# Gated linear attention on one core: k projected in pairs of heads over the full array, its sum on ACT, POOL and PE, and four PSUM slots in the product phase

## The chip, the cores and the metric

One Trainium2 chip, one core of it. The metric is the device time of one execution in microseconds (us).

## What is computed

The input x (4, 512, 128) is normalised to xn. A gate branch (two layers of windowed softmax attention with a gated feed-forward part) gives g = silu(...). A linear-attention branch gives s, and the output is x + s * g. The change touches the linear branch alone:

```python
q = (x @ Wq).reshape(b, s, h, dh)          # h = 64 heads, dh = 64, x is xn
k = (x @ Wk).reshape(b, s, h, dh)
v = (x @ Wv).reshape(b, s, h, dh)
q = relu(q) * SCALE
k = relu(k)
kv = einsum('bsid,bsjd->bsdj', k, v)       # i = j: sums over the heads
out = einsum('bsid,bsdj->bsij', q, kv)
q_norm = einsum('bsid,bsd->bsi', q, k.sum(axis=2))
out = out / (q_norm[..., None] + EPS)
return out.reshape(b, s, h * h) @ Wo + bo
```

Index i of the second operand of kv is summed alone, so kv[d, j] = (sum of k over the heads)[d] * v[j, d]. The kernel uses this: it needs k only as the sum over 64 heads, called k_sum.

## The kernel before

The engines are PE (TensorE, matmuls), ACT (ScalarE), DVE (VectorE), POOL (GpSimd) and SP, which issues DMAs. `gate_branch` runs first. `linear_branch` follows and works in turns of 256 tokens: t = 0 to 7, and a last turn that only finishes. The order on each engine is written out by hand; engines meet through counting semaphores. `filled[kind]` says that PE has filled a PSUM slot, `taken[kind]` that another engine has emptied it.

The 256 tokens of a turn lie as two halves h of 128 columns. A projection unit (`project`, L1376 to L1384) handles 8 heads: for each head three passes of 16-bit parts (high by high, high by low, low by high), for each pass one matmul per half h, 64 weight columns by 128 tokens, the halves going to partitions 0 to 63 and 64 to 127 of PSUM. That is 48 matmuls that each use half of the array's columns. A turn has 8 units each of k, q and v.

A turn t on PE has three phases.
- Product phase: eight groups of two product units (L1398, kind "out", turn t - 1's q and v) and one k unit of turn t. A product unit is 16 fp32 matmuls, 64 rows by 64 columns. The records count a fp32 matmul twice, so a pair of units shows as x64. The even k units have kind "k", the odd ones "late_k".
- q phase: 8 units, and v phase: 8 units. Between them stand the four pieces of `project_out` (L1412, 64 records each), which multiply turn t - 1's result by Wo. They come after q1, q5, v1 and v5 and add up in PSUM banks 6 and 7.

PSUM has 8 banks; a slot is two of them. All units of a turn go round three slots (`slot_of`: place in the list modulo 3), and the fourth pair of banks is kept for the output y. A unit may start when the slot's last user has been taken (`slot_free`). Since k's places in the list are 2, 5, 8, ..., every k unit falls in slot 2, and in turn 0, which has no products, all k units go through that one slot.

Who empties the slots:
- product units: DVE. Two small operations on the denominator (L1332, L1335) and one that divides and stores (L1343).
- "k" units: DVE, with max(., 0) added into k_acc (L1313, L1316). "late_k" units: ACT, with relu (L1278) into rows of v_s that the products no longer need; each waits for such a product unit.
- q: ACT (L1285). v: DVE, times k_sum (L1324), into v_s.

POOL adds the five partial sums (L1226, four additions), folds the eight heads of the result (L1243, L1246) and writes k_sum and its copy in a column of v_s (L1250). `scale_v` waits for that (ksum_ready). The first product unit waits for q7 and v7 to be taken. After piece 3 of `project_out`, ACT scales y (L1292), POOL adds the bias, multiplies by the gate and adds x (L1257 to L1263), and SP stores.

Of the kernel before, what the change touches and what calls it, by code (L numbers as in the profile page):

```python
# [16 lines left out]
P = 128  # L17
# [20 lines left out]
CT = 64  # L38
# [1079 lines left out]
def linear_branch(nc, keep, x, wo, bo, out):  # L1118

    xn_t, gate, psum = (keep[n] for n in ("xn_t", "gate", "psum"))  # L1120
# [4 lines left out]
    NP = NG // 2  # L1125
# [9 lines left out]
    PER = {"k": NP, "late_k": NG - NP, "q": NG, "v": NG, "out": NO}  # L1135
    WEIGHT = {"q": 0, "k": 1, "late_k": 1, "v": 2}
# [6 lines left out]
    with ExitStack() as ctx:  # L1143
# [3 lines left out]
        def sem(name):  # L1147
# [8 lines left out]
        k_acc = sb("k_acc", [P, GH, WT])  # L1156
# [5 lines left out]

        late_rows = [(CT * (n % 2) + WT // 8 * (n // 2), WT // 8) for n in range(NG - NP)]
        late = [v_s[:, first:first + rows, :].rearrange("p s c -> p (s c)")[:, 0:GH * WT].rearrange("p (n s) -> p n s", s=WT)
                for first, rows in late_rows]
        late_acc = late[0]
# [5 lines left out]
        late_added, tree_step, ksum_ready = sem("late_added"), sem("tree_step"), sem("ksum_ready")  # L1172
# [12 lines left out]
        def slot(kind, g):  # L1185
            first = 2 * slot_of(kind, g)
            return psum[:, first:first + 2, :].rearrange("p a c -> p (a c)")

        def by_head(kind, g):

            return slot(kind, g).rearrange("p (n s) -> p n s", s=WT)

# [26 lines left out]
        def _(pool):  # L1219
            pool.wait_ge(wo_in, 3 * 16)  # L1220

            def add_late(t, place, part):

                if place:
                    pool.wait_ge(late_added, nth(t, NP, place - 1))
                nc.gpsimd.tensor_tensor(late_acc, late_acc, part, ALU.add).then_inc(late_added, 1)  # L1226

            def add_all_late(t):

                pool.wait_ge(taken["late_k"], done("late_k", t, 1))  # L1230
                add_late(t, 0, late[1])
                pool.wait_ge(taken["late_k"], done("late_k", t, 2))
                add_late(t, 1, late[2])
                pool.wait_ge(taken["k"], done("k", t, NP - 1))
                add_late(t, 2, k_acc[:, :, :])
                pool.wait_ge(taken["late_k"], done("late_k", t, 3))
                add_late(t, 3, late[3])

            def sum_heads(t):

                pool.wait_ge(late_added, nth(t, NP, NP - 1))
                for k, n in enumerate((4, 2)):
                    nc.gpsimd.tensor_tensor(late_acc[:, 0:n, :], late_acc[:, 0:n, :], late_acc[:, n:2 * n, :], ALU.add) \  # L1243
                        .then_inc(tree_step, 1)
                    pool.wait_ge(tree_step, nth(t, 3, k))
                nc.gpsimd.tensor_tensor(k_sum[:, :], late_acc[:, 0, :], late_acc[:, 1, :], ALU.add).then_inc(tree_step, 1)  # L1246
                pool.wait_ge(tree_step, nth(t, 3, 2))
                if t:
                    pool.wait_ge(filled["out"], done("out", t, NO - 1))
                nc.gpsimd.tensor_copy(v_s[:, :, LD:LD + 1], k_sum[:, :].unsqueeze(2)).then_inc(ksum_ready, 1)  # L1250
# [22 lines left out]
        def _(act):  # L1273
            def take_late_k(t, n):
                act.wait_ge(filled["late_k"], done("late_k", t, n))
                if t:
                    act.wait_ge(filled["out"], done("out", t, 4 * n + 3))
                nc.scalar.activation(late[n], by_head("late_k", n), ACT.Relu) \  # L1278
                    .then_inc(taken["late_k"], 1)
# [15 lines left out]
            for t in range(TURNS + 1):  # L1295
                for n in range(NG):
                    if n % 2 and t < TURNS:
                        take_late_k(t, n // 2)
                if t < TURNS:
                    for g in range(NG):  # L1300
                        take_q(t, g)
                if t:
                    take_y(t - 1)

        @block.vector
        def _(dve):
# [176 lines left out]
```

## Time and profile before

| | us |
|---|---|
| median of 3 runs | 991.07 (990.74 to 997.94) |
| the profiled execution | 991.09 |
| its span | 989.3 |

The page's "busy" is the time in which an engine executes. "Idle before, releaser" is how long an engine waited and for what. In the timeline each row has start, duration, engine, line, operation, shapes, count and, in brackets, the wait before it. The ends of matmuls are modelled, so distances are read from start to start.

### The profile page before, as it was taken

To read this page: it belongs to the slowest core of one execution; us is meant where nothing else is said; L and a number is where in the kernel's file an instruction comes from. 1 tells how busy PE (TensorE), PEld (TensorE's weight loads), DVE (VectorE), ACT (ScalarE), POOL (GpSimd) and SP (SyncE) were. 2 spreads that over 40 slices of the span, in tenths; PEclk is the share of its full clock that TensorE was granted. 3 is DMA by queue.
4 is the path that set the end of the run, shared out by engine and by line. 5 is a ranking of instruction groups with operands and counts; after the bars stand their busy time and mean duration, and the time that the engine had idled before them with its cause. 6 is when DMAs were issued, how large, how long until landed. Compare 5 with 4: busy or idle time off the path is not lost.

```text
span 989.3 us, 41263 instructions
## 1 busy us (share of the span) xinstructions
PE 861.3 (87%) x19080; PEld 672.3 (68%) x19080; DVE 586.3 (59%) x987; ACT 406.2 (41%) x945; POOL 361.8 (37%) x480
## 2 busy tenths in 40 slices
PE   2687989999599999876799989989899998999976
PEld 0344555555355555534788989889899898898966
DVE  7768779888588787633075281662725727348171
ACT  1267677877388888633312113022130221312200
POOL 6466656575367675200404023040140401403100
PEclk9589999999799999978799999999999999999999
DMA  7004100000000000004400000000000000000000
GB/s 218 1 1 185 73 2 2 1 2 1 1 2 1 2 2 2 2 0 85 101 5 4 3 16 4 14 4 4 15 4 14 5 3 15 4 10 8 4 9 7
DMA packets 12540, 20.67 MB, mean 21 GB/s; under 512 B 3236, under 2 KB 11216, under 8 KB 11728
## 3 DMA queue, kind: packets, MB, share of 16 engines
q1 hardware_dynamic: 12368, 18.03, 6.2%
q8 instruction: 150, 2.46, 1.0%
q14 instruction: 22, 0.18, 0.1%
HBM read 16.98 MB, written 1.05 MB: 18 GB/s over the span
## 4 chain that ended last, share of the span: by engine, by line
PE 44%; DVE 7%; issue 2%; ACT 0%; POOL 0%; POOLq 0%; DVEq 0%
PE psum L1383 27%; PE psum L1412 12%; PE psum L1398 5%; DVE k_acc L1316 2%; DVE o_s L1343 2%; DVE v_s L1324 1%; DVE k_acc L1313 1%; DVE recip L1335 1%; DVE denom L1332 1%; ACT v_s L1278 0%; POOLq L1143 0%; POOL y_sb L1259 0%; POOL y_sb L1257 0%; ACT y_sb L1292 0%; DVEq L1323 0%
## 5 line engine op out<-in xcount | busy, mean ns | idle before, releaser
L1383 PE MATMUL psum<-xn_t,lin_w 128*64 128x128 f16 x9216 | 281.7, 221 | 17.5 <-DVE k_acc L1316 6.8
L1383 PEld LDWEIGHTS psum<-xn_t,lin_w 128*64 128x64 f16 x9216 | 265.1, 111 | 29.1 <-DVE k_acc L1316 9.0
L1324 DVE TENSOR_TENSOR v_s<-psum,k_sum 128x1024 f32<-128x1024 f32 x64 | 78.4, 1225 | 214.8 <-PE psum L1383 209.9
L1226 POOL TENSOR_TENSOR v_s<-v_s 128x1024 f32<-128x1024 f32 x24 | 56.8, 2368 | 189.2 <-ACT v_s L1278 141.0
L1412 PE MATMUL psum<-wo_sb,o_s 64*128 64x128 f32 x2048 | 122.1, 275 | 1.6 <-DVE o_s L1343 1.6
L1412 PEld LDWEIGHTS psum<-wo_sb,o_s 64*128 64x128 f32 x2048 | 116.6, 188 | 4.3 <-issue 1.7
L1278 ACT ACTIVATE v_s<-psum 128x1024 f32<-128x1024 f32 x32 | 32.8, 1025 | 207.6 <-PE psum L1383 207.6
L529 ACT ACTIVATE prob<-psum,negmax,rn 128x128 f32<-128x128 f32 x256 | 113.2, 464 | 4.1 <-POOL negmax L410 2.7
L1398 PE MATMUL psum<-v_s,q_s 64*64 64x65 f32 x4096 | 85.3, 223 | 27.4 <-DVE v_s L1324 11.9
L1398 PEld LDWEIGHTS psum<-v_s,q_s 64*64 64x64 f32 x4096 | 71.6, 134 | 39.0 <-DVE v_s L1324 12.9
L1285 ACT ACTIVATE q_s<-psum 128x1024 f32<-128x1024 f32 x64 | 65.6, 1025 | 76.1 <-PE psum L1383 76.1
L1343 DVE TENSOR_TENSOR o_s<-psum,recip 128x512 f32<-128x512 f32 x128 | 88.5, 691 | 4.4
L1257 POOL TENSOR_TENSOR y_sb<-y_sb,bo_sb 128x256 f32<-128x256 f32 x8 | 5.8, 730 | 233.0 <-ACT y_sb L1292 233.0
L419 POOL TENSOR_TENSOR prob<-prob,rinv 128x512 f32<-128x512 f32 x64 | 65.5, 1041 | 36.0 <-DVE rinv L740 35.8
L905 PE MATMUL psum<-wqkv_sb,res 128*64 128x512 f32 x256 | 68.1, 656 | 9.6 <-ACT qk_sq L512 7.6
L1292 ACT ACTIVATE y_sb<-psum,w_scale 128x256 f32<-128x256 f32 x8 | 3.8, 476 | 139.7 <-PE psum L1412 139.7
L986 PEld LDWEIGHTS psum<-p_t,v_tok 128*64 128x64 f32 (+1 forms) x1024 | 35.7, 140 | 33.2 <-issue 24.4
L529 ACT ACTIVATION_READ_ACCUMULATOR prob<-psum,negmax,rn 128x1 f32 x256 | 54.1, 211 | 0.0
L1043 PE MATMUL psum<-h2n,w_sb 128*128 128x512 f32 (+1 forms) x96 | 47.0, 627 | 7.4 <-issue 5.0
L702 DVE TENSOR_REDUCE smax<-psum 128x8 f32<-128x1024 f32 x32 | 39.1, 1221 | 23.6 <-PE psum L947 23.6
L430 POOL TENSOR_TENSOR gate<-gate,qk_sin 128x1024 f32<-128x1024 f32 x22 | 52.0, 2363 | 1.6 <-DVE qk_sin L726 1.6
L986 PE MATMUL psum<-p_t,v_tok 128*64 128x64 f32 (+1 forms) x1024 | 37.4, 225 | 14.6 <-ACT p_t L500 12.5
(144 smaller groups left out, 1237.8 us busy)
## 6 DMA issues: line engine op xcount, KB each, us to landing
wo_sb<-in_L_attn_Wo SPq DMA_DIRECT2D x2, 2048.0 KB, 18.0
lin_w<-in_L_attn_Wq SPq DMA_DIRECT2D x1, 2048.0 KB, 8.2
lin_w<-in_L_attn_Wk SPq DMA_DIRECT2D x1, 2048.0 KB, 13.4
lin_w<-in_L_attn_Wv SPq DMA_DIRECT2D x1, 2048.0 KB, 17.8
wqkv_sb<-in_L_ffn_wqkv SPq DMA_DIRECT2D x2, 768.0 KB, 5.2
lin_w<-in_L_attn_x SPq DMA_DIRECT2D x2, 512.0 KB, 6.1
lin_w<-rotary SPq DMA_DIRECT2D x1, 1024.0 KB, 7.2
x_back<-in_L_attn_x SPq DMA_DIRECT2D x8, 128.0 KB, 2.1
```

Of the source, the lines that this page charges most:

```text
L419: nc.gpsimd.tensor_tensor(prob[:, heads, :], prob[:, heads, :], rinv[:, heads].unsqueeze(2).broadcast_to([P, FH // 2, 2 * WIN]), ALU.mult) ...
L430: nc.gpsimd.tensor_tensor(rot_of(n), rot_of(n), qk_sin[:, :, :].rearrange("p h d -> p (h d)"), ALU.add).then_inc(sum_ready, 1)
L529: e = nc.scalar.activation(prob[:, h, :], psum[:, S_BANK + half, i * 2 * WIN:(i + 1) * 2 * WIN], ACT.Exp, bias=negmax[:, h:h + 1], scale=r ...
L905: last = nc.tensor.matmul(psum[b * HALF:(b + 1) * HALF, QK_BANK + a, :], res[:, 2 * pair + b, w * WIN:(w + 1) * WIN], wqkv[:, layer, a * I ...
L986: last = nc.tensor.matmul(psum[r * HALF:(r + 1) * HALF, O_BANK, first:first + WIN], v_tok[rows, b, head * FD:(head + 1) * FD], p_t[rows, r ...
L1226: nc.gpsimd.tensor_tensor(late_acc, late_acc, part, ALU.add).then_inc(late_added, 1)
L1285: nc.scalar.activation(q_s[:, :, g * GH:(g + 1) * GH], by_head("q", g).rearrange("p n s -> p s n"), ACT.Relu).then_inc(taken["q"], 1)
L1324: nc.vector.tensor_tensor(v_s[:, :, g * GH:(g + 1) * GH], by_head("v", g).rearrange("p n s -> p s n"), k_sum[:, :].unsqueeze(2).broadcast_ ...
L1343: nc.vector.tensor_tensor(to, by_token(g)[:, :, :, 0:LD].rearrange("p h s j -> p j h s"), by, ALU.mult).then_inc(taken["out"], 1)
L1383: last = nc.tensor.matmul(by_head(kind, g)[h * HALF:(h + 1) * HALF, n, :], weight(WEIGHT[kind], i, a), xn_t[:, b, t, h, :], start=(k == 0) ...
L1398: last = nc.tensor.matmul(by_token(g)[u * HALF:(u + 1) * HALF, h, n, 0:LD + 1], q_s[rows, s, :], v_s[rows, s, 0:LD + 1], start=True, stop= ...
L1412: last = nc.tensor.matmul(psum[:, Y_BANK + u, 0:DIM], o_s[rows, j, :], wo_sb[rows, j, :], start=(j == 0), stop=(j == LD - 1))
```

## The change

k units are projected by `project_k`: the weights of two heads (128 columns) at once against all 256 tokens, 12 matmuls per unit in place of 48. A pair of heads lies on the 128 partitions, the tokens of both halves along the free axis. All eight k units have one kind. From turn 1 on, ACT empties all eight with relu (`take_k`) and POOL adds them (`add_k`, seven additions), in place of two kinds and the tree on POOL. In turn 0 DVE does both, in `sum_k`, for all eight. What is left to add, 4 pairs and 2 heads of a pair, is done by PE: `fold_k`, 8 fp32 matmuls by a stacked identity (`fold`), in a slot of its own after q3. DVE copies the result to k_sum and to the column of v_s (`take_ksum`).

The product phase goes round four slots (place modulo 4); the q and v phases keep three. The pieces of `project_out` come after q3 (behind the fold), q7, v3 and v7, in place of q1, q5, v1 and v5. Because y's banks are now the fourth slot, the third product unit waits for y to be taken, and piece 0 waits for k7 to be taken.

```diff
-        UNITS_OF_TURN += [("out", 2 * n), ("out", 2 * n + 1), ("late_k" if n % 2 else "k", n // 2)]
-    UNITS_OF_TURN += [("q", g) for g in range(NG)] + [("v", g) for g in range(NG)]
-    SLOTS = 3
+        UNITS_OF_TURN += [("out", 2 * n), ("out", 2 * n + 1), ("k", n)]
+    KSUM_AFTER = NG // 2
+    UNITS_OF_TURN += [("q", g) for g in range(KSUM_AFTER)] + [("ksum", 0)] + [("q", g) for g in range(KSUM_AFTER, NG)]
+    UNITS_OF_TURN += [("v", g) for g in range(NG)]
+    PRODUCT_PHASE = 3 * NG
+    SLOT_OF = {unit: place % 4 if place < PRODUCT_PHASE else (place - PRODUCT_PHASE) % 3
+               for place, unit in enumerate(UNITS_OF_TURN)}
...
+            def add_k(t, n):
+
+                pool.wait_ge(taken["k"], done("k", t, n))
+                if n > 1:
+                    pool.wait_ge(k_added, nth(t - 1, NG - 1, n - 2))
+                nc.gpsimd.tensor_tensor(k_acc[:, :, :], k_acc[:, :, :], k_parts[n], ALU.add).then_inc(k_added, 1)
...
-                add_all_late(t)
-                sum_heads(t)
                 if t:
+                    for n in range(1, NG):
+                        add_k(t, n)
                     finish(t - 1)
...
+            def take_k(t, n):
+                act.wait_ge(filled["k"], done("k", t, n))
+                if n == 0:
+                    act.wait_ge(filled["ksum"], done("ksum", t - 1, 0))
+                if n % 2:
+                    act.wait_ge(filled["out"], done("out", t, 2 * n + 1))
+                nc.scalar.activation(k_parts[n], by_pair(n), ACT.Relu).then_inc(taken["k"], 1)
...
+            def take_ksum(t):
+
+                dve.wait_ge(filled["ksum"], done("ksum", t, 0))
+                folded = slot("ksum", 0)[:, 0:WT]
+                nc.vector.tensor_copy(k_sum[:, :], folded).then_inc(ksum_ready, 1)
+                if t:
+                    dve.wait_ge(filled["out"], done("out", t, NO - 1))
+                nc.vector.tensor_copy(v_s[:, :, LD:LD + 1], folded.unsqueeze(2)).then_inc(taken["ksum"], 1)
+                dve.wait_ge(ksum_ready, t + 1)
...
+                if place == Y_SLOT and t > 1:
+                    pe.wait_ge(y_taken, t - 1)
...
+            def project_k(g, t):
+                slot_free("k", g, t)
+                for n in range(GH // 2):
+                    for k, (a, b) in enumerate(PASSES):
+                        last = nc.tensor.matmul(by_pair(g)[:, n, :], weight(WEIGHT["k"], g * GH + 2 * n, a, heads=2),
+                                                xn_t[:, b, t, :, :].rearrange("p h s -> p (h s)"),
+                                                start=(k == 0), stop=(k == len(PASSES) - 1))
+                last.then_inc(filled["k"], 1)
+
+            def fold_k(t):
+
+                slot_free("ksum", 0, t)
+                if t == 0:
+                    pe.wait_ge(fold_ready, 1)
+                    pe.wait_ge(taken["k"], done("k", t, NG - 1))
+                else:
+                    pe.wait_ge(k_added, nth(t - 1, NG - 1, NG - 2))
+                for n in range(GH // 2):
+                    for h in range(2):
+                        last = nc.tensor.matmul(slot("ksum", 0)[h * HALF:(h + 1) * HALF, 0:WT], fold[:, :],
+                                                k_acc[:, n, h * WT:(h + 1) * WT], start=(n == 0), stop=(n == GH // 2 - 1))
+                last.then_inc(filled["ksum"], 1)
...
                     pe.wait_ge(taken["out"], done("out", c + 1, NO - 1))
+                    if c + 1 < TURNS:
+                        pe.wait_ge(taken["k"], done("k", c + 1, NG - 1))
...
-                after = {("q", 1): 0, ("q", 5): 1, ("v", 1): 2, ("v", 5): 3} if t else {}
+                after = {("q", 3): 0, ("q", 7): 1, ("v", 3): 2, ("v", 7): 3} if t else {}
...
+                            if (kind, g) == ("q", KSUM_AFTER - 1):
+                                fold_k(t)
```

On PE, from the last products of a turn to the first of the next, the order before is this (psum<-v_s,q_s are the products, psum<-xn_t,lin_w the projections, psum<-wo_sb,o_s the pieces; the first x144 are k7, q0 and q1):

```order
L1398 MATMUL psum<-v_s,q_s 64x65 x32
L1383 MATMUL psum<-xn_t,lin_w 64x128 x144
L1412 MATMUL psum<-wo_sb,o_s 128x128 x32
L1383 MATMUL psum<-xn_t,lin_w 64x128 x192
L1412 MATMUL psum<-wo_sb,o_s 128x128 x32
L1383 MATMUL psum<-xn_t,lin_w 64x128 x192
L1412 MATMUL psum<-wo_sb,o_s 128x128 x32
L1383 MATMUL psum<-xn_t,lin_w 64x128 x192
L1412 MATMUL psum<-wo_sb,o_s 128x128 x32
L1383 MATMUL psum<-xn_t,lin_w 64x128 x96
L1398 MATMUL psum<-v_s,q_s 64x65 x32
```

In the changed kernel the same place on PE reads as follows (L1389 is `project_k`, L1380 `project`, L1404 the fold, L1432 the pieces, L1418 the products):

```order
L1418 MATMUL psum<-v_s,q_s 64x65 x32
L1389 MATMUL psum<-xn_t,lin_w 128x256 x12
L1380 MATMUL psum<-xn_t,lin_w 64x128 x192
L1404 MATMUL psum<-k_acc,fold 64x128 x8
L1432 MATMUL psum<-wo_sb,o_s 128x128 x32
L1380 MATMUL psum<-xn_t,lin_w 64x128 x192
L1432 MATMUL psum<-wo_sb,o_s 128x128 x32
L1380 MATMUL psum<-xn_t,lin_w 64x128 x192
L1432 MATMUL psum<-wo_sb,o_s 128x128 x32
L1380 MATMUL psum<-xn_t,lin_w 64x128 x192
L1432 MATMUL psum<-wo_sb,o_s 128x128 x32
L1418 MATMUL psum<-v_s,q_s 64x65 x32
```

A piece now stands between the last v unit and the first products, and the fold between q3 and piece 0.

On POOL the work of one turn before, with the finishing of the turn before it at the end:

```order
L1226 TENSOR_TENSOR v_s<-v_s 128x1024 x2
L1226 TENSOR_TENSOR v_s<-v_s,k_acc 128x1024
L1226 TENSOR_TENSOR v_s<-v_s 128x1024
L1243 TENSOR_TENSOR v_s<-v_s 128x512
L1243 TENSOR_TENSOR v_s<-v_s 128x256
L1246 TENSOR_TENSOR k_sum<-v_s 128x128
L1250 COPY v_s<-k_sum 128x128
L1257 TENSOR_TENSOR y_sb<-y_sb,bo_sb 128x256
```

And in the changed kernel, one turn and the start of the next:

```order
L1234 TENSOR_TENSOR k_acc<-k_acc,v_s 128x1024 x7
L1241 TENSOR_TENSOR y_sb<-y_sb,bo_sb 128x256
L1243 TENSOR_TENSOR y_sb<-y_sb,gate 128x256
L1247 TENSOR_TENSOR x_back<-y_sb,x_back 128x256
L1234 TENSOR_TENSOR k_acc<-k_acc,v_s 128x1024 x7
```

Seven large additions stand where four large and four smaller operations stood; the three that finish y keep their place behind them.

## Rows read from the trace of the kernel before

**Rows 1.** The page: busy time of each engine, and the chain by line.
```profile
PE 861.3 (87%) x19080; PEld 672.3 (68%) x19080; DVE 586.3 (59%) x987; ACT 406.2 (41%) x945; POOL 361.8 (37%) x480
...
PE psum L1383 27%; PE psum L1412 12%; PE psum L1398 5%; DVE k_acc L1316 2%; DVE o_s L1343 2%; DVE v_s L1324 1%; DVE k_acc L1313 1%; DVE recip L1335 1%; DVE denom L1332 1%; ACT v_s L1278 0%; POOLq L1143 0%; POOL y_sb L1259 0%; POOL y_sb L1257 0%; ACT y_sb L1292 0%; DVEq L1323 0%
```
**Rows 2.** The timeline of PE: turn 7 from its first products, and the last turn.
```profile
888.52 1.16 PE L1398 MATMUL psum<-v_s,q_s 64*64 64x65 f32 x64 [1.48 <-DVE v_s L1324]
889.61 1.53 PE L1383 MATMUL psum<-xn_t,lin_w 128*64 128x128 f16 x48
891.08 1.24 PE L1398 MATMUL psum<-v_s,q_s 64*64 64x65 f32 x64
892.74 1.53 PE L1383 MATMUL psum<-xn_t,lin_w 128*64 128x128 f16 x48 [0.43 <-DVE k_acc L1313]
...
907.70 0.44 PE L1398 MATMUL psum<-v_s,q_s 64*64 64x65 f32 x10 [0.64 <-issue]
...
910.92 4.29 PE L1383 MATMUL psum<-xn_t,lin_w 128*64 128x128 f16 x144 [0.23 <-DVE k_acc L1316]
915.14 3.84 PE L1412 MATMUL psum<-wo_sb,o_s 64*128 64x128 f32 x64
918.91 5.55 PE L1383 MATMUL psum<-xn_t,lin_w 128*64 128x128 f16 x192
924.39 3.84 PE L1412 MATMUL psum<-wo_sb,o_s 64*128 64x128 f32 x64
...
951.02 1.16 PE L1398 MATMUL psum<-v_s,q_s 64*64 64x65 f32 x64 [1.48 <-DVE v_s L1324]
...
969.55 14.56 PE L1412 MATMUL psum<-wo_sb,o_s 64*128 64x128 f32 x256 [1.59 <-DVE o_s L1343]
```
**Rows 3.** The timeline of DVE in the same product phase.
```profile
889.27 0.23 DVE L1332 TENSOR_SCALAR denom<-psum,lin_eps 128x8 f32<-128x8 f32 x1 [0.90 <-PE psum L1398]
...
890.38 0.22 DVE L1332 TENSOR_SCALAR denom<-psum,lin_eps 128x8 f32<-128x8 f32 x1
...
891.48 1.21 DVE L1313 TENSOR_SCALAR k_acc<-psum 128x1024 f32<-128x1024 f32 x1
```
**Rows 4.** The timeline of turn 0, and the first products of turn 1.
```profile
459.45 2.77 PE L1383 MATMUL psum<-xn_t,lin_w 128*64 128x128 f16 x48 [1.05 <-PEq L174]
...
462.26 1.23 DVE L1313 TENSOR_SCALAR k_acc<-psum 128x1024 f32<-128x1024 f32 x1 [3.12 <-PE psum L1383]
...
463.54 1.53 PE L1383 MATMUL psum<-xn_t,lin_w 128*64 128x128 f16 x48 [1.32 <-DVE k_acc L1313]
...
483.01 24.53 PE L1383 MATMUL psum<-xn_t,lin_w 128*64 128x128 f16 x816 [1.32 <-DVE k_acc L1316]
...
509.03 1.16 PE L1398 MATMUL psum<-v_s,q_s 64*64 64x65 f32 x64 [1.49 <-DVE v_s L1324]
```
**Rows 5.** Windows of turn 0 for PE, with the granted clock.
```profile
core 0: us, PE busy (x), PEclk, DMA share, GB/s
459.40:462.40 3.00, 2.77 (x48) 0.50 0.79 175
462.40:466.00 3.60, 1.53 (x48) 0.99 1.25 255
```
**Rows 6.** The timeline of the gate branch: matmuls with 128 weight columns, and fp32.
```profile
206.88 1.03 PE L917 MATMUL psum<-wqkv_sb,res 128*64 128x512 f32 x4
...
402.57 1.04 PE L930 MATMUL psum<-ident,gate 128*128 128x128 f32 x8
402.57 0.80 PEld L930 LDWEIGHTS psum<-ident,gate 128*128 128x128 f32 x7 [0.29 <-issue]
...
404.48 0.59 PE L941 MATMUL psum<-mask_h,ident_h 128*128 128x512 bf16 x2
```
**Rows 7.** The timeline of ACT and POOL: relu of k, then additions.
```profile
900.01 1.02 ACT L1278 ACTIVATE v_s<-psum 128x1024 f32<-128x1024 f32 x1 [4.67 <-PE psum L1383]
901.11 2.38 POOL L1226 TENSOR_TENSOR v_s<-v_s 128x1024 f32<-128x1024 f32 x1 [13.93 <-ACT v_s L1278]
...
483.24 4.89 POOL L1226 TENSOR_TENSOR v_s<-v_s 128x1024 f32<-128x1024 f32 x2 [47.91 <-DMA bo_sb<-in_L_attn_bo]
```

More of the change, by code:

```diff
@@ L1155, in linear_branch @@
         o_s = sb("o_s", [P, LD, WT])
-        k_acc = sb("k_acc", [P, GH, WT])
+        k_acc = sb("k_acc", [P, GH // 2, 2 * WT])
+        fold = sb("fold", [P, HALF])
         k_sum = sb("k_sum", [P, WT])
@@ L1161, in linear_branch @@
         y_sb = sb("y_sb", [P, 2, DIM])
[L1163 to L1166, printed above, removed]
+        spent = [(CT * (n % 2) + WT // 8 * (n // 2), WT // 8) for n in range(NG - 1)]
+        k_parts = [k_acc[:, :, :]]
+        for first, rows in spent:
+            part = v_s[:, first:first + rows, :].rearrange("p s c -> p (s c)")[:, 0:GH * WT]
+            k_parts.append(part.rearrange("p (n s) -> p n s", s=2 * WT))
         wo_in = sem("lin_wo_in")
@@ L1185, in slot @@
         def slot(kind, g):
-            first = 2 * slot_of(kind, g)
+            first = 2 * SLOT_OF[kind, g]
             return psum[:, first:first + 2, :].rearrange("p a c -> p (a c)")
@@ L1191, in by_head, with by_pair @@
             return slot(kind, g).rearrange("p (n s) -> p n s", s=WT)
+        def by_pair(g):
+            return slot("k", g).rearrange("p (n s) -> p n s", s=2 * WT)
         def by_token(g):
@@ L1220, in _ @@
             pool.wait_ge(wo_in, 3 * 16)
[L1222 to L1250, printed above, removed]
+            def add_k(t, n):
[3 more added lines that the diff above has]
+                nc.gpsimd.tensor_tensor(k_acc[:, :, :], k_acc[:, :, :], k_parts[n], ALU.add).then_inc(k_added, 1)
             def finish(c):
@@ L1295, in _ @@
             for t in range(TURNS + 1):
-                for n in range(NG):
-                    if n % 2 and t < TURNS:
-                        take_late_k(t, n // 2)
+                if 0 < t < TURNS:
+                    for n in range(NG):
+                        take_k(t, n)
                 if t < TURNS:
@@ L1344, in take_out @@
                                         ALU.mult).then_inc(taken["out"], 1)
+            for part in range(2):
+                rows = slice(part * HALF, (part + 1) * HALF)
+                last = nc.vector.tensor_copy(fold[rows, :], ident[rows, rows])
+            last.then_inc(fold_ready, 1)
             for t in range(TURNS + 1):
-                for n in range(NG):
-                    if t:
-                        for g in (2 * n, 2 * n + 1):
-                            invert(t, g)
-                            take_out(t, g)
-                    if n % 2 == 0 and t < TURNS:
-                        sum_k(t, n // 2)
+                if t:
+                    for g in range(NO):
+                        invert(t, g)
+                        take_out(t, g)
+                else:
+                    for n in range(NG):
+                        sum_k(n)
                 if t < TURNS:
+                    take_ksum(t)
                     for g in range(NG):
@@ L1365, in slot_free, with weight @@
                     before, b = UNITS_OF_TURN[(place - back) % len(UNITS_OF_TURN)]
-                    if runs_in(before, turn) and slot_of(before, b) == slot_of(kind, g):
+                    if runs_in(before, turn) and SLOT_OF[before, b] == SLOT_OF[kind, g]:
                         pe.wait_ge(taken[before], done(before, turn, b))
                         return
-            def weight(which, head, part):
+            def weight(which, head, part, heads=1):
                 chunk, col = divmod(which * LIN + head * LD, SPLIT)
                 at = (2 * chunk + part) * SPLIT + col
-                return lin_parts[:, at:at + LD]
+                return lin_parts[:, at:at + heads * LD]
             def project(kind, g, t):
                 slot_free(kind, g, t)
-                first = NP * GH if kind == "late_k" else 0
                 for n in range(GH):
-                    i = first + g * GH + n
+                    i = g * GH + n
                     for k, (a, b) in enumerate(PASSES):
```

41 lines of the change are left out of this document (14 added, 27 removed).

## The prediction

> **What bounds the kernel now.** I read the page's chain first. Most of it in the linear branch is PE: projections 27% of the span, pieces of project_out 12%, products 5%; DVE's k_acc, o_s and v_s together have 6% [rows 1]. So PE is the engine that ends last, but it is held up by DVE in places. The timeline of PE says where. A turn runs from its first products to the next turn's: 951.02 - 888.52 = 62.50 us for turn 7, and (951.02 - 509.03) / 7 = 63.14 us as the mean of turns 1 to 7 [rows 2, 4].
>
> I split a turn into what PE needs when nothing holds it up, from start to start. A pair of product units takes 889.61 - 888.52 = 1.09. A k unit between products takes 1.46 to 1.47 (891.08 - 889.61); I use 1.46. Four q or v units take 924.39 - 918.91 = 5.48, so 1.37 each. A piece takes 918.91 - 915.14 = 3.77 [rows 2]. That is 8 x (1.09 + 1.46) + 16 x 1.37 + 4 x 3.77 = 20.4 + 21.9 + 15.1 = 57.4 us. The mean turn has 63.14, so 5.7 us per turn are waits. 1.48 of them stand at the turn's start, where the first products wait for DVE to scale v7. The other 4.2 lie in the product phase: it goes from 888.52 to the end of k7 at about 910.92 + 1.41 = 912.33 in turn 7, 23.8 against 20.4 [rows 2]. Its rows say "DVE k_acc" and "issue". The timeline of DVE gives the reason: a product unit costs DVE 890.38 - 889.27 = 1.11 and a "k" unit about 1.13 more (891.48, next step at 892.61), so 16 x 1.10 + 4 x 1.13 = 22.1, plus the 0.75 until its first input [rows 2, 3]. DVE is the bound of the product phase and PE that of the rest.
>
> Turn 0 is another case. Its k units go through one slot, so PE and DVE or ACT take turns: unit at 459.45, DVE at 462.26, next unit at 463.54 [rows 4]. The eight of them take 483.01 - 459.45 + 1.44 = 25.0, and turn 0 as a whole 509.03 - 459.45 = 49.58. PE starts it at a granted clock of 0.50, 1.2 GHz, and has 0.99 in the next window [rows 5].
>
> **The change part by part.**
>
> *The full array.* A unit today is 24 pairs of matmuls side by side; 5.48 / 4 / 24 = 57 ns per pair, against 128 columns at 2.4 GHz = 53.3, so 3.7 ns of overhead each. The new unit is 12 matmuls over 256 columns: 12 x (106.7 + 3.7) = 1.32 us. To this comes what a k unit pays for standing between products, 1.46 - 1.37 = 0.09. I take 1.41. It saves only 0.05 per unit, 0.4 per turn: the array was already full, with two narrow matmuls abreast. Before has no f16 matmul with 128 weight columns. The nearest are a bf16 pair of 512 columns in 0.59 us and fp32 transposes with 128 weight columns, eight records in 1.04 us with seven loads of 0.80 us in total beside them: the load hides behind the streaming [rows 6]. Bounds of the unit: 12 x 106.7 = 1.28 below; above, load and stream one after the other, 12 x (0.11 + 0.107) + 0.09 = 2.70. I take the value near the rows.
>
> The Trainium skill, page "TensorE: Matmul & The Clock Gate", section "The mechanism", says that a weight load overlaps running matmuls only when it goes to another row group. All loads of the new unit use all rows, so that rule speaks for 2.70. The transposes above also use all rows, and they overlap.
>
> *DVE loses k.* From turn 1 on DVE has only products in the product phase: 0.75 + 16 x 1.10 = 18.4 us, below PE's 8 x (1.09 + 1.41) = 20.0. Does PE then ever wait for a slot? Count from the phase's start, group n every 2.50. DVE takes product 2n at 2.50n + 1.83 and 2n + 1 at 2.50n + 2.93. With four slots k unit n needs product 2n - 1, taken at 2.50n + 0.43, and starts at 2.50n + 1.09; product 2n + 1 needs product 2n - 2, taken at 2.50n - 0.67, and starts at 2.50n + 0.55; product 2n needs k unit n - 2, which ACT takes 1.1 after its end, at 2.50n - 1.4. The least slack is 0.66 us. So the product phase becomes 20.0 and the 4.2 go. The "issue" stalls in it (0.64 in one row [rows 2]) I count as gone too, since a k unit issues 12 matmuls and loads in place of 48; kept, they cost 1 to 2 per turn.
>
> *ACT and POOL.* ACT needs 1.02 per k unit, one every 2.50, and has q7 of the turn before long behind it. POOL's addition has 2.38 in one row, and two take 4.89, so 2.44 each [rows 7]. The first can start when k1 is taken, at 5.00 + 1.1 = 6.1; k arrives every 2.50, so the seventh ends at about 6.1 + 7 x 2.44 = 23.2 or k7's 21.1 + 2.4 = 23.5. Before it, POOL's three operations on y (some 2.4 us) wait for a y that is ready 0.6 after the start. The fold is reached at 20.0 + 5.48 = 25.5. Slack 2.0, cost 0. Were it gone, each addition slower by x would cost 7x less 2.0.
>
> *The fold.* Eight fp32 matmuls of 128 columns, two abreast. The nearest row has four records, two matmuls of 512 columns abreast, in 1.03 us with its tail, for the same number of columns per half of the array [rows 6]. I take 0.9 us per turn; bounds 0.85 and 1.2. DVE then makes two small copies, which v0 needs only four units and two pieces later: 0.
>
> *The pieces.* Piece 3 now stands between v7 and the first products. DVE's scaling of v7 needs the 1.48 of wait, the piece lasts 3.77: the wait goes in turns 1 to 7, and stays in the one after turn 0. Late next is y: ACT takes it about 0.6 into the phase, and the third product unit, which needs its slot, starts at 2.5. Piece 0 waits for k7 (taken at 21.1) and product 15 (18.4), and starts at 26.4. Nothing. SP's stores move with y, no later than before for the last turn.
>
> The Trainium skill, page "TensorEngine Tiling (Array Packing)", section "Key Properties", says that a change of tiling mode drains the engine. The rows agree with a drain of about 0.09 per k unit between products. The change adds one, from k7 to q0; at that price it is 0.6 us over the kernel.
>
> *Turn 0.* Eight k units over four slots run back to back. DVE empties them at 1.23 plus a gap, about 1.28, just below PE's 1.32. So 8 x 1.32 = 10.6, plus the slow start: at 0.50 of the clock for 2.8 to 4.1 us, which costs half of that, 1.4 to 2.0; I take 1.7. Then 21.9 for q and v, 0.9 for the fold, 1.5 for the wait that stays: 36.6 against 49.58, saving 13.0. The load of Wo runs until about 483 but nothing in turn 0 uses it.
>
> *The last turn* has 951.02 to 969.55 for the products, DVE at 1.10 per unit, and 14.56 for the pieces [rows 2]. Nothing of it changes: 0.
>
> **Sum.** A turn: 20.0 + 21.9 + 15.1 + 0.9 = 57.9 against 63.14, saving 5.24, times 7 = 36.7. With turn 0's 13.0 it is 49.7. The profiled execution had 991.09, which is the runs' median within 0.02, so 991.1 - 49.7 = 941.4 us.
>
> **Rivals.**
> 1. *The loads don't hide, slower.* All of it hangs on a k unit of 2.70. In general the change costs 64k - 139.9 us, where k is the unit's time (7 x (8k - 16.52) for the turns, 8k - 24.3 for turn 0). At 2.70 this is +32.9: 1024.0 us. It turns from gain to loss at 2.19 us per unit, 175 ns per matmul. For it: no row has this form, and today's neighbours alternate column halves. Against: the transposes of rows 6. 6%.
> 2. *POOL is late.* An addition slowed to 3.0 by DVE at work beside it would end the seventh at 6.1 + 21.0 = 27.1 and hold the fold by 1.6, 11 us in all: 952.6. Against: the row of 2.38 stands among DVE's product operations, (888.52 to 912.33), that of 4.89 for two outside of it [rows 2, 7]. 7%.
> 3. *The product phase keeps part of its loss.* The issue stalls stay (about 1.3) and the array's change of shape costs 0.2 per unit and not 0.09 (0.9 per turn). Then 7 x 2.2 = 15: 957. For it: the phase still has the same 32 x 8 matmuls of products, and the stalls lie in them. 14%.
> 4. *Turn 0 gains more or less*, or the unit is at 1.28: within 935 to 947, part of the forecast's own spread.
>
> **How the numbers follow.** The forecast, 935 to 949 around 941.4, has 70%; rival 3 14%, rival 2 7%, rival 1 6%, and 3% something better than 935. The range 933 to 958 takes in the forecast and rivals 2 and 3 and leaves out rival 1. A measurement of this kernel can tell about 1% from no change, 10 us. All cases but rival 1, and a stray one between, are faster by more: 0.93 faster, 0.02 within 1%, 0.05 slower.
>
> **What would show it.** In the profile after: the distance between the first products of two turns is 57.9; k units start 1.41 before the next products; the wait of 1.48 before a turn's first products is there once, not eight times; the additions on POOL end before the fold starts, and the row of the fold has no wait for POOL; turn 0 lasts 36.6 and PE doesn't wait for k_acc in it; DVE's gap in the product phase is a wait for PE. The forecast is wrong if a k unit takes over 1.6, if the fold's row names POOL, or if turns stay above 60.

## The result, and the profile after

The changed kernel takes 948.86 us (median of 4 runs, 948.15 to 951.05) against 993.04 for the kernel before, run beside it: ratio 0.9566, 95% interval 0.9533 to 0.9599. The profiled execution took 949.35, its span is 947.5. The forecast was 941.4 in a range of 933 to 958. One execution of e7_warm_last, 1119.58 us at a granted clock of 0.752, belongs to the chip's slower state and is left out of its median.

The first lines of the page and the chain by line, which answer to [rows 1]:

```profile
span 947.5 us, 36866 instructions
PE 851.2 (90%) x16904; PEld 655.9 (69%) x16904; DVE 565.9 (60%) x981; ACT 430.7 (45%) x969; POOL 378.3 (40%) x465
...
PE psum L1380 19%; PE psum L1432 13%; PE psum L1389 9%; PE psum L1418 7%; DVE o_s L1334 1%; PE psum L1404 1%; DVE k_acc L1299 1%; DVE recip L1326 0%; DVE denom L1323 0%; DVE v_s L1315 0%; POOLq L1147 0%; POOL y_sb L1243 0%; POOL y_sb L1241 0%; ACT y_sb L1277 0%; DVEq L1298 0%
```

PE's busy time fell by only 10 us for a span 42 us shorter: waits went, not work. The timeline of PE in turn 7 and at the end, beside [rows 2]:

```profile
848.48 1.16 PE L1418 MATMUL psum<-v_s,q_s 64*64 64x65 f32 x64
849.57 1.48 PE L1389 MATMUL psum<-xn_t,lin_w 128*128 128x256 f16 x12
850.99 1.16 PE L1418 MATMUL psum<-v_s,q_s 64*64 64x65 f32 x64
...
868.56 5.55 PE L1380 MATMUL psum<-xn_t,lin_w 128*64 128x128 f16 x192
873.94 1.04 PE L1404 MATMUL psum<-k_acc,fold 128*64 128x128 f32 x16
874.91 3.84 PE L1432 MATMUL psum<-wo_sb,o_s 64*128 64x128 f32 x64
...
906.44 1.63 PE L1418 MATMUL psum<-v_s,q_s 64*64 64x65 f32 x96
...
924.89 17.48 PE L1432 MATMUL psum<-wo_sb,o_s 64*128 64x128 f32 x256 [2.59 <-DVE o_s L1334]
```

The turn takes 906.44 - 848.48 = 57.96 us with no wait on PE. The k unit has 1.42, the product phase 20.08, the fold 0.97. The last turn has 18.45 for the products (18.53 before), but 17.48 for the pieces where [rows 2] has 14.56. Turn 0, beside [rows 4]:

```profile
457.46 13.53 PE L1389 MATMUL psum<-xn_t,lin_w 128*128 128x256 f16 x96 [1.14 <-PEq L174]
471.08 3.65 PE L1380 MATMUL psum<-xn_t,lin_w 128*64 128x128 f16 x124
477.14 3.67 PE L1380 MATMUL psum<-xn_t,lin_w 128*64 128x128 f16 x68 [2.41 <-issue]
...
500.03 1.16 PE L1418 MATMUL psum<-v_s,q_s 64*64 64x65 f32 x64 [1.41 <-DVE v_s L1315]
```

Turn 0 takes 42.57 us, not 36.6. PE stops for 2.41 in the middle of a unit, waiting for nothing that the program names. Windows of the same execution give the granted clock of these stretches, and of the pieces at the end:

```profile
core 0: us, PE busy (x) PEld busy (x) DVE busy (x) ACT busy (x) POOL busy (x), PEclk, DMA share, GB/s
474.70:477.10 2.40, 0.03 (x2) 0.00 (x0) 0.00 (x0) 0.31 (x1) 0.00 (x0) 0.99 1.03 208
477.10:480.60 3.50, 3.46 (x68) 3.46 (x69) 0.00 (x0) 1.02 (x1) 0.00 (x0) 0.52 0.58 106
...
924.90:928.00 3.10, 3.10 (x28) 3.10 (x30) 0.00 (x0) 0.00 (x0) 0.00 (x0) 0.50 0.00 0
```

During the stop the DMA engines are full (Wo's load). After it, and in the first pieces of the last turn, the granted clock is about 0.50, the level of 1.2 GHz.

From the first q unit to the first products, turn 0 takes 500.03 - 471.08 = 28.95 us, where the forecast's terms (21.9 + 0.9 + 1.5) give 24.3. The eight k units before it take 13.6 where it has 12.3: the clock stayed at 0.50 until 463.4.

Where the 41.8 us of span came from, before against after: the gate branch, which is the same in both, 459.45 to 457.46 (-2.0); turn 0, 49.58 to 42.57 (-7.0); turns 1 to 7, 441.99 to 406.41 (-35.6); the last turn's products and pieces, 33.09 to 35.93 (+2.8).

### The profile page after: what moved, and what is told of

Its sections match the earlier page's. It is cut to its first block, busy times and chain, and to the rows that moved or that the text cites. A ratio compares the mean times of both kernels' runs of the same rounds, so it can differ in the third digit from the quotient of the medians.

```text
span 947.5 us, 36866 instructions
## 1 busy us (share of the span) xinstructions
PE 851.2 (90%) x16904; PEld 655.9 (69%) x16904; DVE 565.9 (60%) x981; ACT 430.7 (45%) x969; POOL 378.3 (40%) x465
## 4 chain that ended last, share of the span: by engine, by line
PE 48%; DVE 2%; issue 0%; POOL 0%; POOLq 0%; ACT 0%; DVEq 0%
PE psum L1380 19%; PE psum L1432 13%; PE psum L1389 9%; PE psum L1418 7%; DVE o_s L1334 1%; PE psum L1404 1%; DVE k_acc L1299 1%; DVE recip L1326 0%; DVE denom L1323 0%; DVE v_s L1315 0%; POOLq L1147 0%; POOL y_sb L1243 0%; POOL y_sb L1241 0%; ACT y_sb L1277 0%; DVEq L1298 0%
## 5 line engine op out<-in xcount | busy, mean ns | idle before, releaser
L1380 PE MATMUL psum<-xn_t,lin_w 128*64 128x128 f16 x6144 | 179.6, 220 | 2.8 <-issue 2.6
L1380 PEld LDWEIGHTS psum<-xn_t,lin_w 128*64 128x64 f16 x6144 | 174.2, 111 | 7.7 <-issue 4.6
L1234 POOL TENSOR_TENSOR k_acc<-k_acc,v_s 128x1024 f32<-128x1024 f32 x49 | 115.9, 2365 | 94.4 <-ACT v_s L1264 89.5
L1432 PE MATMUL psum<-wo_sb,o_s 64*128 64x128 f32 x2048 | 125.1, 279 | 2.6 <-DVE o_s L1334 2.6
L1432 PEld LDWEIGHTS psum<-wo_sb,o_s 64*128 64x128 f32 x2048 | 119.5, 192 | 5.8 <-DVE o_s L1334 2.7
L1389 PE MATMUL psum<-xn_t,lin_w 128*128 128x256 f16 x768 | 96.6, 279 | 1.1 <-PEq L174 1.1
L1264 ACT ACTIVATE v_s<-psum 128x1024 f32<-128x1024 f32 x49 | 50.2, 1025 | 73.5 <-PE psum L1389 73.5
L1418 PE MATMUL psum<-v_s,q_s 64*64 64x65 f32 x4096 | 76.1, 223 | 7.0 <-DVE o_s L1334 5.2
L1389 PEld LDWEIGHTS psum<-xn_t,lin_w 128*128 128x128 f16 x768 | 71.8, 99 | 14.1 <-issue 1.3
L1418 PEld LDWEIGHTS psum<-v_s,q_s 64*64 64x64 f32 x4096 | 67.1, 137 | 19.5 <-issue 10.3
```

The source lines that it names most:

```text
L1234: nc.gpsimd.tensor_tensor(k_acc[:, :, :], k_acc[:, :, :], k_parts[n], ALU.add).then_inc(k_added, 1)
L1380: last = nc.tensor.matmul(by_head(kind, g)[h * HALF:(h + 1) * HALF, n, :], weight(WEIGHT[kind], i, a), xn_t[:, b, t, h, :], start=(k == 0) ...
L1389: last = nc.tensor.matmul(by_pair(g)[:, n, :], weight(WEIGHT["k"], g * GH + 2 * n, a, heads=2), xn_t[:, b, t, :, :].rearrange("p h s -> p ...
L1418: last = nc.tensor.matmul(by_token(g)[u * HALF:(u + 1) * HALF, h, n, 0:LD + 1], q_s[rows, s, :], v_s[rows, s, 0:LD + 1], start=True, stop= ...
L1432: last = nc.tensor.matmul(psum[:, Y_BANK + u, 0:DIM], o_s[rows, j, :], wo_sb[rows, j, :], start=(j == 0), stop=(j == LD - 1))
```

## The experiments

Each is an edit to the changed kernel. Times are medians; turns are distances between first products in the profile. Each was run beside the kernel before and not beside the changed one. The kernel before had medians of 987.69 to 993.04 in these sets, so differences between totals of some 5 us are not told apart, and the argument rests on the turns. "Issue" in brackets is a wait for which the profile shows no other engine or DMA.

**Three slots.** 

> The changed kernel with three PSUM slots in the product phase instead of four (y keeps its own banks). My count for turns 1 to 7 has the second product of a group needing the slot of the second product before it 0.12 us before it would start: so the turns stay at 57.96 us (0 to +0.5 each), and DVE's relief, not the fourth slot, took the waits away. Turn 0 has all its k units in one slot again, each waiting for DVE: 8 x 2.75 = 22 or more against 13.5, so 9 to 12 us slower. The last turn goes back to one product at a time. Total 955 to 961 us. Rival: the fourth slot took the waits of the product phase away; then turns grow by 2 us or more and the total is above 970.

```diff
-    SLOT_OF = {unit: place % 4 if place < PRODUCT_PHASE else (place - PRODUCT_PHASE) % 3
+    SLOT_OF = {unit: place % 3 if place < PRODUCT_PHASE else (place - PRODUCT_PHASE) % 3
...
```

The rest of the edit moves PE's wait for y from the third product unit to piece 0. 958.45 us. A turn takes 58.63, 0.67 more. Turn 0 takes 51.2, 8.7 more: its k units wait 9.2 us in all for DVE's k_acc, and the clock is at 0.50 until 475.9. It has no stop named issue: its q units start at 483.5, after the last of Wo has landed. The fourth slot is worth turn 0 and little elsewhere, as my theory had it, though both figures lie just outside what I expected (0 to 0.5, and 9 to 12).

**Pieces early.** 

> The changed kernel with pieces 2 and 3 of project_out after v1 and v5, as before the change, so that no piece stands between v7 and the first products. My theory: the wait of 1.4 to 1.5 us for DVE's scaling of v7 comes back in turns 1 to 7, 7 x 1.45 = 10.2 us: about 959 us. Rival: the wait is only moved (DVE would be late for something else), and the total changes by less than 3 us.

```diff
-                after = {("q", 3): 0, ("q", 7): 1, ("v", 3): 2, ("v", 7): 3} if t else {}
+                after = {("q", 3): 0, ("q", 7): 1, ("v", 1): 2, ("v", 5): 3} if t else {}
```

961.04 us; the wait is back before each turn's first products (1.41) and a turn takes 59.57, 1.61 more.

**Narrow k.** 

> The changed kernel with each k unit done by 48 matmuls of 64 weight columns and 128 tokens, two abreast, into the same places of PSUM; all else, the fold too, stays. My theory: a unit goes from 1.41 to 1.46, so 0.05 x 56 = 3 us over turns 1 to 7 and about 0.4 in turn 0; the total is 951 to 953 us if PE has no more waits for instructions. If the issue waits of the kernel before came from the number of instructions in the product phase, they come back with up to 1.3 us per turn: up to 962. Rival: the full array is what brought the gain, and the total is above 970.

```diff
...
-                        last = nc.tensor.matmul(by_pair(g)[:, n, :], weight(WEIGHT["k"], g * GH + 2 * n, a, heads=2),
...
+                    for h in range(2):
+                        for k, (a, b) in enumerate(PASSES):
+                            for r in range(2):
+                                last = nc.tensor.matmul(by_pair(g)[r * HALF:(r + 1) * HALF, n, h * WT:(h + 1) * WT],
+                                                        weight(WEIGHT["k"], g * GH + 2 * n + r, a), xn_t[:, b, t, h, :],
...
```

988.89 us: ratio to the kernel before 1.0007 (0.9971 to 1.0043). All that the change had brought was gone, which my rival had and my theory had not. Turns 1 to 7 take 62.42 on average, and turn 0 takes 50.9, 8.4 more than in the changed kernel, with two stops named issue of 6.72 and 4.46 us. The timeline of PE in turn 6's product phase:

```profile
881.58 1.16 PE L1420 MATMUL psum<-v_s,q_s 64*64 64x65 f32 x64
...
890.26 0.94 PE L1420 MATMUL psum<-v_s,q_s 64*64 64x65 f32 x49 [0.56 <-issue]
891.12 1.53 PE L1391 MATMUL psum<-xn_t,lin_w 128*64 128x128 f16 x48
892.58 0.69 PE L1420 MATMUL psum<-v_s,q_s 64*64 64x65 f32 x31
894.00 0.70 PE L1420 MATMUL psum<-v_s,q_s 64*64 64x65 f32 x33 [0.73 <-issue]
894.63 1.53 PE L1391 MATMUL psum<-xn_t,lin_w 128*64 128x128 f16 x48
896.09 0.92 PE L1420 MATMUL psum<-v_s,q_s 64*64 64x65 f32 x47
897.48 0.47 PE L1420 MATMUL psum<-v_s,q_s 64*64 64x65 f32 x17 [0.46 <-issue]
897.87 1.53 PE L1391 MATMUL psum<-xn_t,lin_w 128*64 128x128 f16 x48
899.33 1.16 PE L1420 MATMUL psum<-v_s,q_s 64*64 64x65 f32 x63
901.22 0.21 PE L1420 MATMUL psum<-v_s,q_s 64*64 64x65 f32 x1 [0.73 <-issue]
...
905.24 1.11 PE L1391 MATMUL psum<-xn_t,lin_w 128*64 128x128 f16 x33 [0.69 <-issue]
906.16 5.72 PE L1380 MATMUL psum<-xn_t,lin_w 128*64 128x128 f16 x192
```

The phase lasts 906.16 - 881.58 = 24.58 us against 20.08. The unit itself is 1.46, as expected. But PE now stops at even distances. Between one stop and the next stand 49 + 48 + 31 = 128 matmul records, then 33 + 48 + 47 = 128, then 17 + 48 + 63 = 128. Each record has its weight load, so that is 256 instructions every time. These stops are 3.74, 3.48, 3.74 and 4.02 us apart. There are 42 in turns 1 to 7. Where one follows another within a phase, 35 times, 128 records lie between them and 3.45 to 4.02 us, on average 3.64. So the supply is about 256 / 3.64 = 70 instructions per us, and a group of two product units and a narrow k unit wants 224 in 2.55 us, 88 per us. The q and v units want 96 in 1.37 us, 70 per us, just at the supply, and in turn 7 of the changed kernel they run without stops.

The DMA view of the same stretch, 886 to 906 us, has a queue of its own for instructions (packets, MB, share of the 16 DMA engines):

```profile
q8 instruction: 5, 0.08, 1.8%
```

Five packets in 20 us, 16 KB each: that is one for every stop, 64 bytes per instruction. Their share, 1.8% of 16 engines, is about 1.15 us each, so the packet itself fills less than a third of the 3.64 us.

The same spacing is in the kernel before, where I had passed over it as "issue stalls". Turn 7, and the waits of PE from 509 to 952 us:

```profile
903.95 0.68 PE L1398 MATMUL psum<-v_s,q_s 64*64 64x65 f32 x26 [0.42 <-issue]
904.56 1.53 PE L1383 MATMUL psum<-xn_t,lin_w 128*64 128x128 f16 x48
906.02 1.04 PE L1398 MATMUL psum<-v_s,q_s 64*64 64x65 f32 x54
```

```profile
PE psum L1398 <- DVE v_s L1324: 11.9, 8, 1.5
PE psum L1398 <- issue: 8.9, 16, 0.8
PE psum L1383 <- DVE k_acc L1313: 3.0, 7, 0.4
PE psum L1383 <- DVE k_acc L1316: 2.8, 12, 0.3
PE psum L1383 <- issue: 1.2, 4, 0.4
```

26 + 48 + 54 = 128 records lead to the stop at 907.70 in [rows 2], 3.75 us later. Over turns 1 to 7 the trace of before has 10.1 us of waits named issue and 5.8 named k_acc. The Trainium skill, page "Runtime: NRT & Kernel Launch", section "Instruction fetch mechanics", has instructions fetched in blocks of 256 and calls the cost mostly hidden; the trace agrees with the block and not with the hiding.

**DVE on half of k.** 

> The changed kernel with DVE doing the relu of the odd k units in turns 1 to 7 (four per turn of 1.2 us), as it took half of k before. My theory: DVE becomes the bound of the product phase again with 0.75 + 16 x 1.10 + 4 x 1.13 = 22.9 us of work against PE's 20.06, less what the fourth slot lets PE run ahead (about 1): 1 to 2.8 us per turn, total 956 to 968 us. Rival: DVE was not the bound and four slots hide it: less than 3 us.

The edit gives the odd k units to DVE (relu into the same place, a wait to keep the order). 958.05 us, and 59.28 per turn, 1.32 more; three k units per turn wait for DVE's o_s, by 0.25 to 0.40.

**Wide weights, tokens in halves.** 

> The changed kernel with full-array weights for k (128 columns) but the tokens in two halves: 24 matmuls of 128 by 128 per unit in place of 12 of 128 by 256. New theory, from e3_narrow_k: PE's instructions come in blocks of 256 about every 3.75 us, 68 per us. A matmul is two instructions, a fp32 one four, so a group of the product phase has 128 + 24 = 152 instructions (61 per us) in the changed kernel, 128 + 96 = 224 (88 per us) in e3_narrow_k. Here it has 128 + 48 = 176 in about 2.56 us, 69 per us: just at the supply, so no more than a little waiting: a turn of 58.4 to 59.0 us, total 951 to 957. Rival: it is the shape that matters (the pairing of narrow columns, or what a weight load of a new shape costs), and then a turn is either like the changed kernel's 57.96 or above 60.

```diff
...
-                        last = nc.tensor.matmul(by_pair(g)[:, n, :], weight(WEIGHT["k"], g * GH + 2 * n, a, heads=2),
...
+                    for h in range(2):
+                        for k, (a, b) in enumerate(PASSES):
+                            last = nc.tensor.matmul(by_pair(g)[:, n, h * WT:(h + 1) * WT],
+                                                    weight(WEIGHT["k"], g * GH + 2 * n, a, heads=2), xn_t[:, b, t, h, :],
...
```

A turn takes 58.2 (617.17 - 558.96), just under what the count gave; one of the seven had 59.2. With 12, 24 and 48 matmuls per k unit a turn has 57.96, 58.2 and 62.4: flat while the demand is at most the supply, then steep. The first step, from 12 to 24, doubles the matmuls at the same 128 weight columns and costs 0.24 us per turn. The second, from 24 to 48, also halves the width; that the count and not the width stops PE there rests on the distance of 128 records, which is the same across narrow units, products and the kernel before. The total is 954.36; turn 0 lost 7.1 us to two stops.

**The full array without the rest.** 

> The full array alone, as near as can be: three slots in the product phase, pieces 2 and 3 early, DVE on the odd k units, but k projected by 12 wide matmuls and folded by PE. If the three undone parts add up as they did singly (0.67 + 1.61 + 1.32 per turn) a turn is 61.6 us; they may meet, since DVE is late in all three, up to 62.5. Turn 0 as in e1_three_slots, about 51. Total 978 to 986 us. Taken with e3_narrow_k (62.4 us per turn with the narrow units and everything else of the change), this says that there are two bounds of almost the same height in the product phase, DVE's work and PE's supply of instructions, and that either alone keeps most of the loss. Rival: the full array alone brings the turn to 60 us or less, so DVE never mattered much.

980.02 us, ratio 0.9904 (0.9875 to 0.9934); a turn takes 61.77, the product phase 22.3 with waits for DVE and the 1.4 at its start. So of the 5.2 us that a turn lost from 63.14, this kernel brings 1.4, narrow k with all the rest 0.7 (62.42), and both together 5.2. Both kernels carry the fold on PE (0.97 per turn), so neither is one part quite alone.

**Wo late.** 

> The changed kernel with the load of Wo and bo started by the first product unit of turn 1 instead of at the start of the branch (POOL waits for it only before its first use of bo). Theory: in turn 0 PE's wait of 2.4 to 3.9 us in the q phase, and the half clock after it, are there because a block of instructions queues behind Wo's 4 MB; without it turn 0 takes 38 to 39.5 us instead of 42.6. In turn 1 the same load now stands beside products that use 61 instructions per us, and some of it comes back there, 0 to 4 us. Total 944 to 950 us. Rival: the wait in turn 0 has nothing to do with the load and turn 0 stays within 1 us of 42.6.

```diff
+            sp.wait_ge(filled["out"], 1)
             for h in range(2):
                 sp.dma_start(wo_sb[h * HALF:(h + 1) * HALF, :, :], rows).then_inc(wo_in, 16)
...
```

958.98 us, outside what I expected. Turn 0 takes 36.1, with no stop. But turn 1 takes 73.3. The timeline of PE there, and the DMA queues from 502 to 514.5 us and from 514.5 to 516.5:

```profile
517.68 1.80 PE L1419 MATMUL psum<-v_s,q_s 64*64 64x65 f32 x57 [7.25 <-issue]
...
521.40 1.14 PE L1419 MATMUL psum<-v_s,q_s 64*64 64x65 f32 x59
527.17 0.34 PE L1419 MATMUL psum<-v_s,q_s 64*64 64x65 f32 x5 [4.63 <-issue]
```

```profile
q1 hardware_dynamic: 76, 2.29, 86.3%
...
q1 hardware_dynamic: 23, 0.43, 100.6%
q8 instruction: 1, 0.02, 4.0%
```

The load takes its stops along. I had put them at 0 to 4 us; they are 11.9, and with the clock at 0.50 after each the turn is 14.7 longer than in the changed kernel. The second view shows what PE waited for: no packet of instructions came between 502 and 514.5, while the load (q1) held the DMA engines; one came in the next 2 us, and PE went on at 517.68. Between the two stops lie 57 + 12 + 59 = 128 records.

**Wo late, last turn kept busy.** 

> e6_wo_late and in the last turn, ahead of each product unit from the third on, two extra f16 matmuls of 128 by 512 into the slot that the products then overwrite. They compute nothing that is used; they keep PE busy (0.55 + 0.43 of the 1.10 us that DVE needs per unit). Theory: the last pieces took 17.48 us in the changed kernel and 14.56 before because PE's granted clock had fallen to 0.5 among the sparse products; with PE busy it stays at 1.00 and they take 14.6 again, 1.6 to 2.9 us less than without. Rival: the clock falls anyway, or the extra matmuls delay the products, and the last turn is not shorter than 35.9 us (18.45 + 17.48).

```diff
...
+                if t == TURNS and g >= 2:
+                    for part in range(2):
+                        nc.tensor.matmul(slot("out", g)[:, part * 512:(part + 1) * 512], lin_parts[:, 2 * SPLIT:2 * SPLIT + P],
+                                         xn_t[:, HIGH, 0:2, :, :].rearrange("p c h s -> p (c h s)"), start=True, stop=True)
```

955.02 us. The last pieces take 14.56 against 17.02 in e6_wo_late, and products and pieces 33.3 against 35.5. The clock stays at 1.00 through the last turn. But the clock isn't always lost without them. e9_wide_halves, whose last turn is that of the changed kernel, has this (the windows are the clock's stretches there):

```profile
core 0: us, PE busy (x), PEclk, DMA share, GB/s
915.50:918.90 3.40, 3.13 (x104) 0.50 0.00 0
918.90:927.60 8.70, 3.57 (x196) 1.00 0.01 4
927.60:942.20 14.60, 14.55 (x256) 1.00 0.01 2
```

Its products and waits are those of the changed kernel, where the clock fell at 917.4 and again at 924.2, just before the pieces. Here it fell once, among products that DVE paces anyway, and the pieces took 14.56. Of the ten profiles without extra matmuls (both kernels' among them) three have 14.56 and seven 16.2 to 17.5. All three with them have 14.56.

**Last turn kept busy, alone.** 

> The changed kernel with only the two extra matmuls per product unit in the last turn. Last turn from its first products to the end of the pieces: 18.8 + 14.6 = 33.4 us against 35.9; total 946.3 us (945.5 to 947.5). Rival: no difference.

The last turn behaves as expected (first products 904.86, end of the span 943.4; 38.5 in place of 41.1). The whole does not show it: the profiled execution took 945.21, the median is 949.11, above what I expected. This edit's 2.6 us is less than what the unchanged gate branch varies by: turn 0 starts at 453.3 to 466.5 us in the profiles of this kernel and its variants.

**Wo in sixteen pieces.** 

> The changed kernel with Wo loaded in 16 pieces of 256 KB, each issued when the one before has landed, from the start of the branch on, and with the two extra matmuls per product unit of the last turn (as in e8_late_warm). Theory: a block of instructions waits for what is queued ahead of it, and 2 MB are up to 9 us, 256 KB about 1.2. Then turn 0 has no wait named issue above 0.5 us and takes 36.6 us (e6_wo_late 36.1, e8_late_warm 36.6, the changed kernel 42.6), and turn 1 stays at 58 to 58.6 (it had 58.6; e6_wo_late 73.3). The load is done by about 457 + 16 x 3 = 505, before piece 0 needs it. The last turn is 18.8 + 14.56. Total 948.9 - 6.0 - 2.6 = 940 us (938 to 943). Rival: the supply of instructions slows with any load beside it, and turns 0 and 1 together take as long as in the changed kernel (101.2 us): 946 us.

```diff
...
+            for i in range(WO_CHUNKS):
+                h, j = i % 2, i // 2 * (2 * LD // WO_CHUNKS)
+                if i:
+                    sp.wait_ge(wo_in, i * 16)
+                sp.dma_start(wo_sb[h * HALF:(h + 1) * HALF, j:j + 2 * LD // WO_CHUNKS, :],
+                             rows[:, j:j + 2 * LD // WO_CHUNKS, :]).then_inc(wo_in, 16)
...
```

939.03 us (938.82 to 943.14), ratio 0.9471 (0.9429 to 0.9514), the fastest of all. From its timeline of PE and its page:

```profile
455.75 11.91 PE L1394 MATMUL psum<-xn_t,lin_w 128*128 128x256 f16 x96 [1.14 <-PEq L174]
467.77 5.55 PE L1385 MATMUL psum<-xn_t,lin_w 128*64 128x128 f16 x192
...
492.06 1.16 PE L1427 MATMUL psum<-v_s,q_s 64*64 64x65 f32 x64 [1.42 <-DVE v_s L1320]
...
917.34 14.56 PE L1441 MATMUL psum<-wo_sb,o_s 64*128 64x128 f32 x256 [1.31 <-DVE o_s L1339]
```

```profile
wo_sb<-in_L_attn_Wo SPq DMA_DIRECT2D x16, 256.0 KB, 3.4
```

Turn 0 takes 36.3 and turn 1 58.7, with no stop but one of 0.43, as the changed kernel's turn 1 has. From the first q unit to the first products turn 0 takes 24.3, as forecast; where the load in two pieces stops PE among the q units, the profiles have 28.95 to 32.6, and with the load after turn 0 23.9. The same 4 MB beside the same work stop nothing when no more than 256 KB of them are in flight. Two things changed at once, though. The chained pieces also move more slowly: 79 GB/s and 28% of the DMA engines from 456 to 506 us, against 212 GB/s and all of them from 457.5 to 474 in the changed kernel. No run tells the size of a piece from the rate.

**Two more additions on POOL.** 

> The changed kernel with two more additions of the same shape on POOL in turns 1 to 7 (the last part is added once more and taken off again, so the sum keeps its value but for rounding). In the changed kernel the last addition ends 1.8 us before the fold starts (582.30 against 584.11). With 2 x 2.44 = 4.9 us more, the fold waits 3.1 us per turn, and its row names POOL: 7 x 3.1 = 21.5 us, total 970 us (967 to 973). Rival: the slack is larger than it looks, since something after the fold waits anyway: less than 10 us.

980.28 us, more than I expected. From its timeline, POOL's extra additions, the fold and the piece behind it:

```profile
584.38 4.79 POOL L1239 TENSOR_TENSOR k_acc<-k_acc,v_s 128x1024 f32<-128x1024 f32 x2
...
589.31 1.98 PE L1412 MATMUL psum<-k_acc,fold 128*64 128x128 f32 x16 [3.05 <-POOL k_acc L1239]
591.22 4.37 PE L1440 MATMUL psum<-wo_sb,o_s 64*128 64x128 f32 x64
```

The wait is as computed, 21.7 us over the seven turns. But they grew by 29.7 in the profile. In turns 3 to 5 the clock stays at 1.00 and a turn takes 61.23, 3.27 more. In the other four it falls to 0.50 after a pause, as here, where the fold takes 1.98 for 1.04 and the piece 4.37 for 3.84, and a turn takes 62.6 to 64.0.

## Why the prediction was right, and where it was not

- *A turn without waits*, 57.9 us: measured 57.96. Its terms hold singly: k unit 1.41 and 1.42, product phase 20.0 and 20.08, fold 0.9 and 0.97, pieces and projections as before. Turn 1 has 0.66 more.
- *The full array "saves only 0.05 per unit"*: for the unit that is right, for the kernel it is the step that failed in its reason. I gave the four microseconds of the product phase to DVE ("DVE is the bound of the product phase") and took the issue stalls for a remainder of 1 to 2 us per turn. The waits in the trace of before, shown above, already had more under issue than under k_acc. The reason that I gave for counting the stalls as gone, 12 matmuls in place of 48, was right, and its price too small: the narrow units showed that the supply of instructions alone keeps 4.5 of the 5.2. The kernel with DVE's work, three slots and early pieces put back keeps 3.8, of which 1.4 is the wait at the turn's start. The two bounds stood at almost the same height, so the trace of before named now one, now the other, and each part of the change alone brings little. The sum came out because the change lifts both; that its split was wrong didn't show in it, which is luck. Besides, the 4.2 of the product phase is what the mean turn leaves over. Turn 7, whose rows stand beside it, has 23.8 - 20.4 = 3.4.
- *DVE's relief, the pieces, the fourth slot*: shown each by its undoing, 1.3, 1.6 and 0.7 us per turn and 8.7 in turn 0.
- *POOL's slack of 2.0*: measured 1.8 (last addition ends at 872.15 in turn 7, the fold starts at 873.94). The priced wait was right. What the clock loses after such a pause, 1.0 to 2.8 us in four of the seven turns of e5_two_more_adds, was not in "7x less 2.0".
- *Turn 0, 36.6*: measured 42.6, the larger part of the miss of 8. "The load of Wo runs until about 483 but nothing in turn 0 uses it" is the failed sentence: PE's instructions come by DMA too, in packets that wait beside the load. That and the half clock after the stop are 4.7 of the 6.0. The other 1.3 is a slow start of 3.0 in place of 1.7, since the k units alone took 13.6; in e11_chunks_warm, where the clock rose 2.7 us into the turn, they took 12.0, so 1.6 of what that kernel gains in turn 0 isn't the load's. The unchanged gate branch was 2.0 shorter in the profile after, which hides that much of the whole miss.
- *The last turn, 0*: measured +2.8, the granted clock over the pieces. e9_wide_halves shows that the same code can also have 0 there, so this term is 0 to 2.9 by chance, and the forecast had only its lower end.
- *Rival 1*, that loads of 128 columns don't hide behind a stream, is refuted: 1.42 per unit. The rule cited for it doesn't hold for this form. Of rival 3, the dearer change of shape is refuted too: the phase has 8 x 2.51. Its issue stalls didn't stay; with the count of before and DVE relieved (e3_narrow_k) they cost over 4 per turn and not 1.3.

What stays open: why the last turn kept its clock at 1.00 in the profiles of before and of e10_three_undone with the same waits of 0.40 with which e1_three_slots lost it; what keeps blocks of instructions 3.64 us apart when a packet takes about 1.15; and whether the size of a piece or the rate of the load is what stops PE. The runs show that the stop follows the load from turn 0 to turn 1 and goes when the load comes in small chained pieces.

## What to carry to other kernels

Count instructions per microsecond, not only columns: a fp32 matmul has four, an f16 one two, and where PE's row says "issue" at distances of 256 instructions, fewer and larger matmuls are worth far more than their array time says. A large load beside dense PE code can stop it though nobody waits for its data; issue it in small pieces, one after the other. When two engines' waits alternate in a phase, treat them as two bounds and price each with the other lifted.

## What had not been expected

The supply of about 70 instructions per us (256 in 3.64 us); stops of up to 7.25 us for one block beside 2 MB loads; and a pause of 3 us per turn that costs 4.25 on average and up to 6.0, since the clock falls after it in some turns.
